# Moving the coordinates of two groups of rows from VectorE to GpSimd, into the sampling tiles

**Trace summary.** How to read it: one execution, slowest core, us unless ns; L and a number is a source line. 1 busy time by engine, 2 the same in 40 slices (tenths; PEclk the granted TensorE clock), 3 DMA queues, 4 the chain that set the end, 5 groups by cost and what they waited for, 6 DMA issues and landing times.

```text
span 1205.6 us, 37118 instructions; the slowest of 8 cores (1190.9 to 1205.6 us)
## 1 busy us (share of the span) xinstructions
PE 1066.4 (88%) x16094; PEld 970.0 (80%) x16094; DVE 809.8 (67%) x1345; ACT 461.0 (38%) x942; POOL 443.9 (37%) x464
## 2 busy tenths in 40 slices
PE   0984999999987999999999999897869999999997
PEld 0652798888877888888888888797769999999997
DVE  6864898999762111112366555699489999999997
ACT  1543788988674000000200000100255555555542
POOL 1345786323111600001100000333267777778752
PEclk9997899999898999999999999999879999999998
DMA  9579899789505000000000000000000000000000
GB/s 246 118 155 216 143 171 160 166 173 153 121 18 194 2 3 3 2 3 3 2 3 2 3 3 2 1 1 1 1 1 1 1 2 7 1 1 1 8 1 8
DMA packets 60714, 63.33 MB, mean 53 GB/s; under 512 B 15527, under 2 KB 56337, under 8 KB 60039
## 3 DMA queue, kind: packets, MB, share of 16 engines
q1 hardware_dynamic: 53015, 56.57, 22.5%
q10 hardware_dynamic: 7040, 3.02, 1.1%
q0 software_dynamic: 496, 1.35, 0.7%
HBM read 50.24 MB, written 10.69 MB: 51 GB/s over the span
## 4 chain that ended last, share of the span: by engine, by line
PE 74%; issue 9%; DVE 8%; DMA 2%; POOL 2%; ACT 1%; SPq 1%; POOLq 1%; DVEq 1%; ACTq 0%
PE ps L1423 27%; PE ps L1551 15%; PE ps L1342 6%; PE ps L1356 6%; PE ps L1536 6%; DVE pad L1778 4%; PE ps L1330 3%; PE ps L1270 3%; DMA XG<-in_x 1%; PE ps L1378 1%; PE ps L1572 1%; PE ps L1501 1%; DMA work<-kparts 1%; PE ps L1384 1%; POOLq L809 1%
## 5 line engine op out<-in xcount | busy, mean ns | idle before, releaser
L1423 PE MATMUL ps<-pad,w1T 128*64 128x95 f32 (+4 forms) x6840 | 319.3, 247 | 34.5 <-DVE pad L1778 34.3
L1423 PEld LDWEIGHTS ps<-pad,w1T 128*64 128x64 f32 x6840 | 284.8, 137 | 69.4 <-DVE pad L1778 67.2
L1551 PE MATMUL ps<-Fwin,pad 128*128 128x176 f32 x1296 | 219.9, 316 | 7.4 <-issue 6.5
L1778 DVE SCALAR_TENSOR_TENSOR pad<-ps,pad 128x96 f32<-128x96 f32 x190 | 49.0, 258 | 248.7 <-PE ps L1423 247.1
L1551 PEld LDWEIGHTS ps<-Fwin,pad 128*128 128x128 f32 x1296 | 195.4, 191 | 9.6 <-issue 8.1
L870 POOL TENSOR_TENSOR pad<-pad 128x768 f32<-128x768 f32 x108 | 160.1, 1483 | 85.3 <-PE ps L1536 64.3
L1176 ACT ACTIVATE pad<-ps 128x384 f32<-128x384 f32 x216 | 94.3, 488 | 86.3 <-PE ps L1536 86.0
L1536 PE MATMUL ps<-cst,pad 128*128 128x128 f32 x693 | 97.7, 276 | 4.9 <-DVE pad L2044 3.1
L1720 DVE TENSOR_REDUCE pad<-ps 128x8 f32<-128x968 f32 x72 | 83.3, 1157 | 15.6 <-PE ps L1330 15.6
L1727 DVE TENSOR_TENSOR work<-ps,pad 128x968 f32<-128x968 f32 x72 | 83.7, 1162 | 13.8 <-PE ps L1342 13.0
L1536 PEld LDWEIGHTS ps<-cst,pad 128*128 128x128 f32 x693 | 84.7, 143 | 6.6 <-DVE pad L2044 3.2
(11 more groups left out here) (284 smaller groups left out, 1714.0 us busy)
## 6 DMA issues: line engine op xcount, KB each, us to landing
pad<-qparts SPq DMA_DIRECT2D x72, 192.0 KB, 5.9
pad<-values SPq DMA_DIRECT2D x96, 64.3 KB
XG<-in_x SPq DMA_DIRECT2D x4, 1152.0 KB, 12.9
qparts<-work SPq DMA_DIRECT2D x12, 384.0 KB, 5.8
XG<-in_x SPq DMA_DIRECT2D x12, 384.0 KB, 5.0
work<-in_L_conv_feat_s SPq DMA_DIRECT2D x1, 4096.0 KB
work<-kparts SPq DMA_DIRECT2D x36, 96.0 KB, 6.3
work<-values SPq DMA_DIRECT2D x36, 64.3 KB
```

The source lines that it names most:

```text
L1423: m = mm(ps[o, bank, lo:hi], w1T[:, t, o], rows[:, src, t + lo:t + hi], start=False, stop=(t == 8))
L1551: i = mm(ps[:, 3 * (c % 2) + j // 2, 256 * (j % 2):256 * (j % 2) + WINS * CPG], PTS[(2 * c + j // 3) % 4][0:WK, 128 * (j % 3):128 * (j % 3 ...
L1778: V.scalar_tensor_tensor(out=rw, in0=ps[:, bank, 0:W].unsqueeze(1), scalar=0.0, in1=rw, op0=ALU.max, op1=ALU.add).then_inc(S["row_new"], 1)
```

**Old kernel.**

| what | us |
|---|---|
| median of three runs | 1205.57 (1203.79 to 1205.69) |
| the profiled execution's own time | 1207.43 |
| its span on the slowest core (core 2) | 1205.6 |
| TensorE busy | 1066.4 (88%) |
| VectorE busy | 809.8 (67%) |
| ScalarE busy | 461.0 (38%) |
| GpSimd busy | 443.9 (37%) |
| 901 to 935: TensorE, VectorE, ScalarE, GpSimd busy | 33.11, 33.55, 20.07, 27.51 |
| 868 to 901: the same | 23.11, 26.73, 16.07, 17.86 |

**Computes.**

```python
om = _conv3x3(off_feat, w_cm, b_cm)
n = DG * K                                   # 8 * 9 = 72
off_y = om[:, :n].reshape(B, DG, K, H, W)
off_x = om[:, n:2 * n].reshape(B, DG, K, H, W)
mask = jax.nn.sigmoid(om[:, 2 * n:]).reshape(B, DG, K, H, W)
...
py = hh + ky + off_y
px = ww + kx + off_x
y0 = jnp.floor(py)
x0 = jnp.floor(px)
ly = py - y0
lx = px - x0
...
val = (v00 * w00 + v01 * w01 + v10 * w10 + v11 * w11) * mask[:, :, None]
out = jnp.einsum('bgckhw,ogck->bohw', val, wr) + b[None, :, None, None]
```

**Modification.** VectorE's `coordinates` is split. `positions` (the additions to the base coordinates and the distance from the middle) stays on VectorE for all groups, and so does all that remains for the first group (`first_coordinates`). For the second and third groups the rest is a GpSimd function in four parts, run after chunks 9 and 10 of tiles 0, 1 (second group) and 3, 4 (third group). Each group has its own yx, ee and sg buffers; VectorE waits for the coordinates of a group only ahead of the one-hot of its first tile; ScalarE's order of bias, hats and masks is changed.

```diff
@@ -317,12 +317,14 @@
         flat1 = w1T[:].rearrange("p a b -> p (a b)")
         flat2 = w2T[:].rearrange("p a b -> p (a b)")
         oms = [flat1[:, 384 * i:384 * (i + 1)] for i in range(2)]
-        yx = flat2[:, 0:432].rearrange("p (a n) -> p a n", a=2)
-        ee = flat2[:, 432:864].rearrange("p (a n) -> p a n", a=2)
-        sg = flat1[:, 768:984]
-        wja = work[:, oC + 4 * NS:oC + 4 * NS + 216]
-        uv = work[:, oC + 4 * NS + 216:oC + 4 * NS + 648].rearrange("p (a n) -> p a n", a=2)
-        ma = work[:, oC + 4 * NS + 648:oC + 4 * NS + 864]
+        ao[1] = oC + 4 * NS + SAMP * CPG
+
+        def pairs(n):
+            return [carve2(432).rearrange("p (a n) -> p a n", a=2) for _ in range(n)]
+        yx, ee, (uv, uvG) = pairs(OSTEPS), pairs(OSTEPS), pairs(2)
+        sg = [carve2(216) for _ in range(OSTEPS)]
+        wja, ma, wjaG, maG, stepG = (carve2(216) for _ in range(5))
+        assert ao[1] <= 21600
 
         ao[0] = 0
         HU = [carve(SAMP * WA).rearrange("p (s a) -> p s a", a=WA) for _ in range(2)]
@@ -849,6 +851,39 @@
                                         mst.unsqueeze(2).broadcast_to([C, SAMP, WB]), ALU.mult)
 
 
+            COORD_TILES = (0, 1, 3, 4)
+
+            def coordinates(r, part):
+
+                at = slice(216 * r, 216 * r + 216)
+                g.drain()
+                if part == 0:
+                    g.wait_ge(S["omt_xy"], 1 + r + 1)
+                    nc.gpsimd.tensor_scalar(uvG, yx[r], 1.0, float(H - 2), ALU.max, ALU.min)
+                    g.drain()
+                    nc.gpsimd.tensor_scalar(uvG, uvG, 1.0, 1.0 / 3.0, ALU.subtract, ALU.mult)
+                elif part == 1:
+                    nc.gpsimd.tensor_copy(UL[:, at], uvG[:, 0, :])
+                    nc.gpsimd.tensor_scalar(wjaG, uvG[:, 1, :], 1.0 / 3.0, -0.5, ALU.mult, ALU.add)
+                    g.drain()
+                    nc.gpsimd.tensor_scalar(wjaG, wjaG, ROUND, None, ALU.add)
+                    g.drain()
+                    nc.gpsimd.tensor_scalar(wjaG, wjaG, -ROUND, None, ALU.add)
+                elif part == 2:
+                    nc.gpsimd.tensor_scalar(stepG, wjaG, -float(WSTEP), None, ALU.mult)
+                    nc.gpsimd.tensor_copy(WI[:, at], wjaG)
+                    g.drain()
+                    nc.gpsimd.tensor_tensor(VL[:, at], stepG, uvG[:, 1, :], ALU.add)
+                    g.wait_ge(S["om_sig"], 1 + r + 1)
+                    g.wait_ge(S["om_abs"], r + 1)
+                    nc.gpsimd.tensor_scalar(ee[r], ee[r], -1.0, 48.5, ALU.mult, ALU.add)
+                else:
+                    nc.gpsimd.tensor_scalar(ee[r], ee[r], 0.0, 1.0, ALU.max, ALU.min)
+                    g.drain()
+                    nc.gpsimd.tensor_tensor(maG, sg[r], ee[r][:, 0, :], ALU.mult)
+                    g.drain()
+                    nc.gpsimd.tensor_tensor(MS[:, at], maG, ee[r][:, 1, :], ALU.mult).then_inc(S["coord"], 1)
+
             def add_out(t, job):
 
                 g.drain()
@@ -878,6 +913,9 @@
                         row_offsets(t + 1, 1 - par, c - 1)
                     if c == 4 and not last:
                         masked_hat(t + 1, 1 - par)
+                    if c in (9, 10) and t in COORD_TILES:
+                        at = COORD_TILES.index(t)
+                        coordinates(1 + at // 2, 2 * (at % 2) + c - 9)
                     if c == CHUNKS - 1 and not first:
                         add_out(t - 1, job + (chunk_job(EXTRA[3], False) + 3))
             g.wait_ge(S["om_ps"], AHEAD + 2 * 2)
@@ -887,7 +925,6 @@
                 row_offsets(0, 0, j)
             masked_hat(0, 0)
             tile(0, 0, first=True)
-            g.wait_ge(S["coord"], 1 + OSTEPS)
             for t in range(1, TILES - 1):
                 tile(t, t % 2)
             tile(TILES - 1, (TILES - 1) % 2, last=True)
@@ -1129,14 +1166,13 @@
 
 
             def masks(r):
-                act.wait_ge(S["coord"], 1 + r)
                 act.wait_ge(S["omt_xy"], 1 + r + 1)
                 for hf in range(3):
-                    i = nc.scalar.activation(sg[:, SAMP * hf:SAMP * hf + SAMP],
+                    i = nc.scalar.activation(sg[r][:, SAMP * hf:SAMP * hf + SAMP],
                                              ps[:, 2 + hf // 2, 256 * (hf % 2) + 144:256 * (hf % 2) + 216],
                                              ACT.Sigmoid)
                 i.then_inc(S["om_sig"], 1)
-                nc.scalar.activation(ee, ee, ACT.Abs).then_inc(S["om_abs"], 1)
+                nc.scalar.activation(ee[r], ee[r], ACT.Abs).then_inc(S["om_abs"], 1)
 
 
             def hat(part):
@@ -1163,12 +1199,15 @@
             masks(0)
             bias_and_ends(1, 1)
             column_hats(0)
-            row_hats(0, 0, 0)
+            for j in range(2):
+                row_hats(0, 0, j)
             bias_and_ends(2, 0)
             masks(1)
-            for j in range(1, PARTS):
+            for j in range(2, 5):
                 row_hats(0, 0, j)
             bias_and_ends(2, 1)
+            for j in range(5, PARTS):
+                row_hats(0, 0, j)
             masks(2)
 
             def evac(job, dst, src):
@@ -1994,45 +2033,51 @@
 
 
 
-            def coordinates(r):
+            def positions(r):
+
                 pt = ps[:, 2:4, :].rearrange("p b (i s) -> p (b i) s", i=2)[:, 0:3, :]
                 v.wait_ge(S["omt_ps"], 1 + r + 1)
-                V.tensor_tensor(yx[:, 0, :].rearrange("p (i s) -> p i s", i=3), pt[:, :, 0:SAMP], by, ALU.add)
-                V.tensor_tensor(yx[:, 1, :].rearrange("p (i s) -> p i s", i=3), pt[:, :, SAMP:2 * SAMP], bx,
+                V.tensor_tensor(yx[r][:, 0, :].rearrange("p (i s) -> p i s", i=3), pt[:, :, 0:SAMP], by, ALU.add)
+                V.tensor_tensor(yx[r][:, 1, :].rearrange("p (i s) -> p i s", i=3), pt[:, :, SAMP:2 * SAMP], bx,
                                 ALU.add)
                 v.drain()
-
                 V.tensor_scalar(con["basey"], con["basey"], float(ROWS), None, ALU.add)
-                V.tensor_scalar(ee, yx, -47.5, None, ALU.add).then_inc(S["omt_xy"], 1)
-                V.tensor_scalar(uv, yx, 1.0, float(H - 2), ALU.max, ALU.min)
+                V.tensor_scalar(ee[r], yx[r], -47.5, None, ALU.add).then_inc(S["omt_xy"], 1)
+
+            def first_coordinates():
+
+                V.tensor_scalar(uv, yx[0], 1.0, float(H - 2), ALU.max, ALU.min)
                 v.drain()
                 V.tensor_scalar(uv, uv, 1.0, third, ALU.subtract, ALU.mult)
                 v.drain()
-
-                V.tensor_copy(UL[:, bass.ts(r, 216)], uv[:, 0, :])
+                V.tensor_copy(UL[:, 0:216], uv[:, 0, :])
                 V.tensor_scalar(wja, uv[:, 1, :], third, -0.5, ALU.mult, ALU.add)
                 v.drain()
                 V.tensor_scalar(wja, wja, ROUND, None, ALU.add)
                 v.drain()
                 V.tensor_scalar(wja, wja, -ROUND, None, ALU.add)
                 v.drain()
-                V.scalar_tensor_tensor(out=VL[:, bass.ts(r, 216)], in0=wja, scalar=-float(WSTEP),
+                V.scalar_tensor_tensor(out=VL[:, 0:216], in0=wja, scalar=-float(WSTEP),
                                        in1=uv[:, 1, :], op0=ALU.mult, op1=ALU.add)
-                V.tensor_copy(WI[:, bass.ts(r, 216)], wja)
-                v.wait_ge(S["om_sig"], 1 + r + 1)
-                v.wait_ge(S["om_abs"], r + 1)
-                V.tensor_scalar(ee, ee, -1.0, 48.5, ALU.mult, ALU.add)
-                v.drain()
-                V.tensor_scalar(ee, ee, 0.0, 1.0, ALU.max, ALU.min)
-                v.drain()
-                V.tensor_tensor(ma, sg, ee[:, 0, :], ALU.mult)
-                v.drain()
-                V.tensor_tensor(MS[:, bass.ts(r, 216)], ma, ee[:, 1, :], ALU.mult).then_inc(S["coord"], 1)
-                v.drain()
-
-            for r in range(OSTEPS):
+                V.tensor_copy(WI[:, 0:216], wja)
+                v.wait_ge(S["om_sig"], 1 + 1)
+                v.wait_ge(S["om_abs"], 1)
+                V.tensor_scalar(ee[0], ee[0], -1.0, 48.5, ALU.mult, ALU.add)
+                v.drain()
+                V.tensor_scalar(ee[0], ee[0], 0.0, 1.0, ALU.max, ALU.min)
+                v.drain()
+                V.tensor_tensor(ma, sg[0], ee[0][:, 0, :], ALU.mult)
+                v.drain()
+                V.tensor_tensor(MS[:, 0:216], ma, ee[0][:, 1, :], ALU.mult).then_inc(S["coord"], 1)
+                v.drain()
+
+            middles(0, 0)
+            positions(0)
+            first_coordinates()
+            for r in range(1, OSTEPS):
                 middles(r, r)
-                coordinates(r)
+                positions(r)
+            v.drain()
 
 
             oh3 = OH.rearrange("p (s w) -> p s w", w=WINS)
@@ -2080,6 +2125,7 @@
                         one_hot(t, 1)
                     if c == 8 and not last:
                         v.wait_ge(S["g_used"], n)
+                        v.wait_ge(S["coord"], 2 + (t + 1) // (TILES // OSTEPS))
                         one_hot(t + 1, 0)
```

**Predicted.** VectorE's queue bounds 868 to 901 us; with its load moved, TensorE's third contraction sets the start, 4.3 us earlier, kept to the end at 2.45 us a chunk. Predicted 1201.0 us, between 1197.0 and 1203.8 us.

**After the run.** Change in run time: -0.4%.

The kernel took 1201.87 us (median of 16 runs) against 1205.63 us before (16 runs), 3.8 us less. The ratio of the two is 0.996, with a 95% interval of 0.9946 to 0.9974, which is 3 to 6.5 us. The change makes the kernel faster by 0.4%.

A forecast was written before the change was run, and what follows sets the result against it.

The forecast's parts named there:

- VectorE's queue ended last before the first tile: Between 868 and 901 us, VectorE ends last; third group's coordinates run 891.41 to 898.95, then first one-hot, multiply at 900.88.
- The gain is far smaller than the 12.8 us taken off VectorE, since TensorE's chain then sets the start: Before the first tile: other engines aren't ready 12.8 us earlier; first contraction ends near 895, third near 900.2 against 904.49.
- ScalarE's bias, drawn ahead of three hats, moves that chain: Third group, before the first tile: earlier bias moves VectorE's middles from 887.09 to about 883.7, transposes from 888.52 to 885.1.
- The size of the start, 4.3 us: Third multiply waits for TensorE's third contraction, near 900.2 against 904.49 us; the 4.3 us gained stay until the end.
- The one-hots, which GpSimd slows, lie elsewhere and are not touched: Inside the tiles: one-hots, which GpSimd slows from 0.69 to 1.89 us, lie away from GpSimd's new work.
- GpSimd's new work is about 17.5 us and holds nothing up: Four tiles, 4.4 us each, where GpSimd idles; a product comes about 1 us late, needed some 2 us after that.
- The strongest way to slower: In the tiles: parts hold up products, TensorE waits all 17.5 us, kernel takes 1218.8 us; chance of slower 0.05.

**Why the prediction came out right, and where steps of it did not.**

The main cause of the gain: VectorE no longer computes the coordinates of the second and third groups ahead of the first tile, so the first tile starts 2.95 us earlier. Counted from VectorE's first addition of the base coordinates, median of eight cores, its third multiply comes at 32.31 instead of 35.26 us. A second cause: the work put on GpSimd inside tiles 0, 1, 3 and 4 moves its products (row hat times column hat) off VectorE's one-hots in the next tile, another 2.34 us. Together they are 5.3 us of that stretch. The whole kernel went from 1205.63 to 1201.87 us, ratio 0.996 (0.9946 to 0.9974), an interval that holds the 5.3 us. Forecast were 1201.0 us and a gain of 4.3 us, all of it from the start (1205.57 less 4.3 is 1201.3).

- **VectorE's queue ended last before the first tile: right.** With the coordinates put back on VectorE ahead of the first tile, and all else of the change kept, the first multiply came at 30.98 us instead of 27.41, and the stretch from the first addition to VectorE's end took 329.63 us, against 330.03 before and 324.75 with the change.
- **The gain is far smaller than the 12.8 us taken off VectorE, since TensorE's chain then sets the start: right.** VectorE stood idle for 6.11 us ahead of the first multiply, until TensorE's first contraction ended. The forecast had the middles of the third group near 883.7 us, its positions at 886.2, the first multiply near 895 and the third near 900.2. On the slowest core after, reckoned back to the same first addition, they came at 883.65, 886.46, 895.38 and 900.27. The positions were put 0.3 us too early even by the forecast's own step, which moved the transposes ahead of them by 3.4 us and the positions by 3.7.
- **ScalarE's bias, drawn ahead of three hats, moves that chain: right.** With ScalarE's old order put back, the third multiply came at 34.47 us and the stretch took 326.89 us, 2.1 us longer than with the change.
- **The size of the start, 4.3 us: right for the core that was read, too large for most.** The forecast took before from the profiled, slowest core, whose third multiply came at 36.36 us; the slowest core after had it at 32.34, which makes 4.0 us. But the median core before had it at 35.26 us, so that the gain there is 2.95 us. The third group's coordinates took 7.5 us both on the core that was read and on the six cores whose third multiply came at 35.1 to 35.3 us; the first one-hot made the difference. On the core that was read it began 0.02 us behind a product and took 1.89 us, while on the six it began 0.05 to 0.24 us ahead of the product and took 0.57. One of the six:

```profile
894.58 0.57 DVE L2052 TENSOR_TENSOR wcmT<-work,cst 128x396 f32<-128x396 f32 x1
894.82 1.67 POOL L870 TENSOR_TENSOR pad<-pad 128x768 f32<-128x768 f32 x1 [2.42 <-PE ps L1536]
```

- **The one-hots, which GpSimd slows, lie elsewhere and are not touched: wrong.** This step looked only at whether the new operations themselves run beside a one-hot. They don't, but they push the product of the next tile's chunk 0, which had begun 0.2 us ahead of the one-hot, to behind it. The one-hot fell from 1.68 to 0.56 us in tiles 2 and 5 and to 0.80 in tile 4, the tile's other one from 1.84 to between 0.64 and 1.30 us, and these three tiles, each behind one with parts, from 33.6 to 32.4 or 32.5 us. With the arithmetic of the parts left out the tiles were 33.6 us again and the stretch from the third multiply 294.75 us, as before. With useless work of the same kind added in tiles 2, 5 and 6, three more tiles fell to 32.4 us, the whole stretch from 324.75 to 321.36 us, and the kernel's ratio to before was 0.9928 (0.9898 to 0.9957).
- **GpSimd's new work is about 17.5 us and holds nothing up: too small, and not quite so.** The instructions of the parts add up to 21.7 us. A minimum and maximum over 432 elements took 1.66 us, not the 0.9 that the forecast had worked out from other instructions; a multiply and add over as many took 0.55. In tile 0 the parts made TensorE wait 1.56 us for a product, and the time from tile 1's first one-hot to tile 2's became 33.9 instead of 32.7 us. In the other tiles no such loss is seen.
- **The strongest way to slower, that all of the new work holds up the products (1218.8 us): it did not come about.** Only the first of the four tiles shows it, with 1.2 us.

So it was partly luck that the forecast total was close: on the median core the start was taken about 1.4 us too large, and 2.3 us in the tiles were not foreseen.

**What to carry to other kernels.**

When two engines slow each other on some instructions, look not only at whether the moved work overlaps with them, but at what the moved work pushes: the order in which two instructions begin, 0.2 us behind or 0.05 us ahead, was worth 1.1 us on the instruction, and the pushed work 1.1 us per tile. The load taken off an engine is worth what the next queue leaves of it: here 12.8 us less on VectorE gave 2.95 us, and of these 2.2 us hung on the order of another engine's work as well. Where the kernel's whole time varies by more than the effect, measure from a fixed row on every core and take the median; the slowest core may be an exception in just the stretch one reads, as here by 1.1 us.

**What the runs showed of the hardware.**

- GpSimd and VectorE held each other up as whole instructions. A one-hot (two inputs in SBUF) that began 0.06, 0.23 or 0.31 us behind a GpSimd product took 1.84, 1.68 and 1.60 us: each time what was left of the 1.48 us product and 0.43 us more. One that began 0.05 us ahead of the product took 0.56 us, and the product 1.85, 0.37 us more than alone. VectorE's multiply from PSUM (1.26 us) and its sum (1.24 us) took the same beside GpSimd's work and without it. The Trainium skill, "SBUF — State Buffer", section "SBUF: two separate sides", says that the two engines share a port pair as an exclusive lock, that whichever instruction starts first has it for the whole instruction, and that a VectorE instruction with two inputs in SBUF needs it against a GpSimd instruction that reads SBUF. The traces agree, with the numbers above.
- On GpSimd the two-operation instruction's time depended on the operations: 432 elements took 1.66 us for maximum and minimum and for subtract and multiply, 0.55 us for multiply and add; 216 elements took 0.75 us for a lone addition or multiplication, and 0.37 us for multiply and add.
- Adding useless work on GpSimd made the kernel faster: the stretch from VectorE's first addition of the base coordinates to its end went from 324.75 to 321.36 us, ratio of the whole kernel to before 0.9928 (0.9898 to 0.9957), where the change alone had 0.996 (0.9946 to 0.9974).
